# A four-layer transformer kernel: the first pair's early queries prepared inside the projection, and a bias table copied from DRAM to DRAM

### What does this kernel compute?

```python
# layer 0
q = (ln(x, g_in) @ Wq) * scale                  # 16 heads, one shared key and value head
sim = q @ k.T + attn_bias                       # plus a null key; causal mask, key mask
out = ln((softmax(sim) @ v) @ Wo, g_out)
# layer 2
q = l2norm(q) * q_scale;  k = l2norm(k) * k_scale
sim = q @ k.T * SCALE + rel_pos_bias            # rel_pos_bias: a small network over the 2n-1 distances
x = x + layer0(x); x = x + moe1(x); x = x + layer2(x); x = x + moe3(x)
```

### Which lines change?

The table now lies where the projection does not write. Setup stores it once to DRAM (`table_rows`), waits for that, and starts a second DMA that copies it 128 times from DRAM to `bias_table`. The projection of layer 0 no longer waits for `bias_table`; layer 2 does. `split` and the pair's norm factors (`pair_rq`) move to an address that the projection can write. Inside the projection, once the eighth of 16 tiles is read, GpSimd prepares the first four query positions (eight tiles over both batches) of pair 0. At the head of attention GpSimd then makes the second operand first, and prepares the other positions after it.

```diff
 # setup_phase, SyncE
-            sp.dma_start(bias_table[:, :, :], table[:, :].unsqueeze(1).to_broadcast([HEADS, P, POS])).then_inc(keep["table_stored"], 16)
+            sp.dma_start(table_rows[:, :], table[:, :]).then_inc(keep["table_stored"], 16)
+            sp.wait_ge(keep["table_stored"], 16)
+            sp.dma_start(bias_table[:, :, :], table_rows[:, :].unsqueeze(1).to_broadcast([HEADS, P, POS])).then_inc(keep["table_stored"], 16)
 # project_phase
-        @block.sync
-        def _(sp):
-            sp.wait_ge(keep["table_stored"], 16)
+        EARLY = 8
+        early_cuts = [(slice(2 * i, 2 * i + 4), slice(2 * at, 2 * at + 4)) for i, at in ((0, 0), (6, 2))]
 # project_phase, GpSimd, after its memsets
+            qh = q_sb[:, 0, :].rearrange("p (h n d) -> p h n d", h=2, d=DH)
+            split = big["split"]
+            parts = [(qh[:, :, n, :], to) for n, to in early_cuts]
+            if cosine:
+                rq = big["pair_rq"]
                 pool.wait_ge(var_ready, norms + asked)
+                for n, to in early_cuts:
+                    last = nc.gpsimd.tensor_tensor(rq[:, :, n], big["rq"][:, 0:2, n], half[:, 0:8].rearrange("p (h n) -> p h n", h=2), ALU.pow)
+                last.then_inc(rstd_ready, 1)
...
+            pool.wait_ge(q_read, EARLY + 2)
+            for src, to in parts:
+                last = nc.gpsimd.tensor_copy(split[:, :, to, 0:DH], src)
+            link.then(last)
+            for src, to in parts:
+                last = nc.gpsimd.tensor_tensor(split[:, :, to, DH:P], src, split[:, :, to, 0:DH].bitcast(F32), ALU.subtract)
+            link.did(last)
 # attend_phase, GpSimd
-            prepare(0, 0)
+            pool.sem_inc(split_ready, 1)
+            pool.sem_inc(pool_did, steps)
             nulls(0, 0)
-            nulls(0, 1)
+            if cosine:
+                nc.gpsimd.tensor_tensor(rq[:, :, 4:12], big["rq"][:, 0:2, 4:12],
+                                        keep["minus_half"][:, 0:16].rearrange("p (h n) -> p h n", h=2), ALU.pow).then_inc(pool_did, 1)
             cut_bias(0, 0)
-            pool.wait_ge(t_ready, NE + PRE)
-            prepare(0, 1)
             second_operand(3)
             second_operand(0)
+            pool.wait_ge(t_ready, NE + PRE)
+            prepare(0, 1, cosine)
+            nulls(0, 1)
```

More of the change, by code:

```diff
@@ L49 @@
 KB = 1024
-HEADS_AT, TEMPS_AT, PHASE_AT, QB_AT, LATE_AT = 0, 86 * KB + 512, 96 * KB, 159 * KB, 175 * KB
+HEADS_AT, TEMPS_AT, PHASE_AT, TABLE_AT, QB_AT, LATE_AT = 0, 86 * KB + 512, 96 * KB, 154 * KB, 159 * KB, 175 * KB
 class Core:
@@ L186, in scale_weights, with setup_phase @@
     link.then(nc.vector.tensor_reduce(wkv[:, c, KV:KV + HEADS], heads(prod[:, :]), AX.X, ALU.add))
-def setup_phase(nc, a, keep, bias_table, ahead):
+def setup_phase(nc, a, keep, bias_table, table_rows, ahead):
     with ExitStack() as stack:
@@ L427, in project_phase @@
         kss, krs = core.sb("kss", [P, TILES]), core.sb("krs", [P, TILES])
-        assert core.at <= QB_AT
+        first_q = core.sb("first_q", [P, 2, QTILES, DH]) if cosine else None
+        assert core.at <= TABLE_AT
         qb = big["qb"]
@@ L433, in project_phase @@
         var_ready, rstd_ready = keep["var_ready"], keep["rstd_ready"].sem
-        asked = (known < TILES) + cosine
+        asked = (known < TILES) + 2 * cosine
         norms = keep["rstd_ready"].expect(asked) - asked
@@ L468, in _ @@
                 pool.wait_ge(cleared, 4)
-                pool.wait_ge(var_ready, norms + asked)
-                nc.gpsimd.tensor_tensor(krs[:, :], kss[:, :], half[:, 0:TILES], ALU.pow).then_inc(rstd_ready, 1)
+                pool.wait_ge(var_ready, norms + asked - 1)
+                nc.gpsimd.tensor_tensor(krs[:, :], kss[:, :], half[:, 0:TILES], ALU.pow).then_inc(rstd_ready, 1)
+            pool.wait_ge(cleared, 4)
+            link = Chain(pool, keep["pool_did"])
+            qh = q_sb[:, 0, :].rearrange("p (h n d) -> p h n d", h=2, d=DH)
[3 more added lines that the diff above has]
+                rq = big["pair_rq"]
+                pool.wait_ge(var_ready, norms + asked)
+                for n, to in early_cuts:
+                    last = nc.gpsimd.tensor_tensor(rq[:, :, n], big["rq"][:, 0:2, n], half[:, 0:8].rearrange("p (h n) -> p h n", h=2), ALU.pow)
+                last.then_inc(rstd_ready, 1)
+                pool.wait_ge(rstd_ready, norms + asked)
+                pool.wait_ge(q_read, EARLY + 2)
+                for n, to in early_cuts:
+                    last = nc.gpsimd.tensor_tensor(first_q[:, :, to, :], qh[:, :, n, :],
+                                                   rq[:, :, n].unsqueeze(3).to_broadcast([P, 2, 4, DH]), ALU.mult)
+                link.then(last)
+                parts = [(first_q[:, :, :, :], slice(0, QTILES))]
+            pool.wait_ge(q_read, EARLY + 2)
+            for src, to in parts:
+                last = nc.gpsimd.tensor_copy(split[:, :, to, 0:DH], src)
+            link.then(last)
+            for src, to in parts:
+                last = nc.gpsimd.tensor_tensor(split[:, :, to, DH:P], src, split[:, :, to, 0:DH].bitcast(F32), ALU.subtract)
+            link.did(last)
         @block.vector
@@ L492, in query_norms, with floor_norms @@
                                             ALU.add).then_inc(sq_read, 1)
+            def floor_norms(seen, cuts):
+                dve.wait_ge(sq_read, seen + 2)
+                for n in cuts:
+                    last = nc.vector.tensor_scalar(big["rq"][:, :, n], big["rq"][:, :, n], NORM_EPS2, None, ALU.max)
+                return last
             k_raw = kv[:, :, 0:DH]
@@ L506, in keys_split @@
                 if cosine:
-                    dve.wait_ge(rstd_ready, norms + asked)
+                    dve.wait_ge(rstd_ready, norms + asked - 1)
                     link.then(nc.vector.tensor_tensor(kf[:, :, :], kf[:, :, :], krs[:, :].unsqueeze(2).to_broadcast([P, TILES, DH]), ALU.mult))
@@ L565, in _ @@
                 query_norms(k)
+                if cosine and k == EARLY - 1:
+                    floor_norms(EARLY, [n for n, to in early_cuts]).then_inc(var_ready, 1)
                 if k in K_AT:
@@ L568, in _ @@
             if cosine:
-                dve.wait_ge(sq_read, TILES + 2)
-                link.then(nc.vector.tensor_scalar(big["rq"][:, :, :], big["rq"][:, :, :], NORM_EPS2, None, ALU.max))
+                floor_norms(TILES, (slice(4, 12),))
             dve.wait_ge(link.sem, link.n)
@@ L689, in attend_phase @@
     with ExitStack() as stack:
-        core = Core(nc, stack, f"attend{l}", TEMPS_AT)
-        split = core.sb("split", [P, 2, QTILES, P], F32R)
+        core = Core(nc, stack, f"attend{l}", big["temps_at"])
+        split, rq = big["split"], big["pair_rq"]
         qa = [core.sb(f"qa{j}", [P, TOKENS], F32R) for j in range(2)]
@@ L702, in attend_phase @@
             WIDTHS = (SEQ, 6 * P)
-            qf, rq = core.sb("qf", [P, 2, QTILES, DH]), core.sb("rq", [P, 2, NQ])
+            qf = core.sb("qf", [P, 2, QTILES, DH])
             bias = [keep["square"][:, :].rearrange("p (a k) -> p a k", a=2), core.sb("bias1", [P, 2, WIDTHS[1]])]
@@ L826, in _ @@
             if cosine:
-                sp.wait_ge(keep["table_stored"], 16)
+                sp.wait_ge(keep["table_stored"], 32)
             load_bias(0, 0)
@@ L865, in _, with prepare @@
             steps = 3 if cosine else 2
-            def prepare(c, f):
+            def prepare(c, f, powered=False):
                 qh = q_sb[:, bass.ds(c, 1), :].rearrange("p o (h n d) -> p (o h) n d", h=2, d=DH)
@@ L877, in prepare @@
                                                 ALU.pow).then_inc(pool_did, 1)
-                    else:
+                    elif not powered:
                         pool.sem_inc(pool_did, 1)
@@ L1729, in build @@
     bias_table = nc.dram_tensor("bias_table", [HEADS, P, POS], F32, kind="Internal").ap()
+    table_rows = nc.dram_tensor("table_rows", [HEADS, POS], F32, kind="Internal").ap()
     scratch = nc.dram_tensor("scratch", [2, NQ, P], F32, kind="Internal").ap()
@@ L1767, in layer_tiles @@
             assert core.at <= TEMPS_AT
+            core.at = TEMPS_AT
+            big["split"], big["pair_rq"] = core.sb("split", [P, 2, QTILES, P], F32R), core.sb("pair_rq", [P, 2, NQ])
+            assert core.at <= PHASE_AT
+            big["temps_at"] = core.at
             core.at = QB_AT
@@ L1773, in build @@
         big = layer_tiles(0)
[L1774 to L1777, removed]
+        projection_tiles(0, LATE_AT)
+        keep["table"] = Core(nc, stack, "early", TABLE_AT).sb("table", [HEADS, POS])
+        assert TABLE_AT + POS * 4 <= QB_AT
+        setup_phase(nc, a, keep, bias_table, table_rows, lambda sp: load_projection(nc, a, sp, keep, 0, False))
         project_phase(nc, keep, big, 0, False, TILES)
```

### Where does the old version spend its time?

How to read it: one execution, slowest core, us unless ns; L and a number is a source line. 1 busy time by engine, 2 the same in 40 slices (tenths; PEclk the granted TensorE clock), 3 DMA queues, 4 the chain that set the end, 5 groups by cost and what they waited for, 6 DMA issues and landing times. The chain is left out here.

```text
span 1872.4 us, 35723 instructions
## 1 busy us (share of the span) xinstructions
PE 1622.7 (87%) x12252; PEld 1325.2 (71%) x12252; DVE 1170.8 (63%) x2734; ACT 889.8 (48%) x1944; POOL 482.3 (26%) x467
## 2 busy tenths in 40 slices
PE   2594999999999998889869679999999999888898
PEld 2342877887778777777755368887888787777776
DVE  5721666666666625777877356666666664557776
ACT  1222666666666622322213356666666664222222
POOL 1302334333333211300002243444434430120000
PEclk9796999999999998999988889999999999989999
DMA  3497233233333320000000101111111112200000
GB/s 92 47 101 130 82 95 94 93 95 91 96 89 97 90 81 28 28 1 1 1 1 1 39 23 37 56 44 52 40 51 45 51 40 60 74 0 12 12 9 15
DMA packets 53164, 98.00 MB, mean 52 GB/s; under 512 B 5826, under 2 KB 32082, under 8 KB 53076
## 3 DMA queue, kind: packets, MB, share of 16 engines
q1 hardware_dynamic: 53076, 96.84, 20.1%
HBM read 85.03 MB, written 11.80 MB: 52 GB/s over the span
## 5 line engine op out<-in xcount | busy, mean ns | idle before, releaser
L1192 DVE CUSTOM_DVE_ANT_0 attend_sim<-attend_s,attend_bias,attend_ns 128x384 f32<-128x384 f32 (+7 forms) x384 | 312.1, 813 | 258.4 <-PE attend_s L1006 181.5
L1129 ACT ACTIVATE attend_sim<-attend_sim,attend_nmax 128x1024 f32<-128x1024 f32 (+7 forms) x512 | 395.3, 774 | 49.6 <-DVE attend_nmax L1192 40.9
L1013 PE MATMUL attend_t<-keep_ident,attend_sim 128*128 128x128 f32 x2304 | 343.5, 276 | 26.1 <-ACT attend_sim L1129 22.6
L1013 PEld LDWEIGHTS attend_t<-keep_ident,attend_sim 128*128 128x128 f32 x2304 | 267.5, 141 | 91.9 <-ACT attend_sim L1129 63.9
L1124 ACT ACTIVATE attend_pt<-attend_t 128x512 f32<-128x512 f32 (+3 forms) x384 | 188.0, 490 | 265.3 <-PE attend_t L1013 263.2
L1006 PE MATMUL attend_s<-layer_ka,attend_qa 128*128 128x512 f32 (+2 forms) x768 | 274.3, 411 | 35.8 <-DVE attend_nmax L1192 22.7
L1047 PE MATMUL attend_o<-attend_pt,layer_v 128*64 128x128 f32 x4608 | 281.3, 276 | 7.9 <-DVE attend_pt L1170 6.2
L1047 PEld LDWEIGHTS attend_o<-attend_pt,layer_v 128*64 128x64 f32 x4608 | 251.4, 137 | 30.7 <-issue 30.7
L1006 PE MATMUL attend_s<-layer_kb,layer_qb 128*128 128x512 f32 (+2 forms) x768 | 227.2, 350 | 0.0
L1170 DVE COPY attend_pt<-attend_t 128x512 f32<-128x512 f32 (+3 forms) x384 | 211.6, 551 | 4.3 <-PE attend_t L1013 3.1
L1006 PEld LDWEIGHTS attend_s<-layer_ka,attend_qa 128*128 128x128 f32 x768 | 126.1, 191 | 79.2 <-DVE attend_nmax L1192 42.3
(11 more groups left out here) (223 smaller groups left out, 2528.8 us busy)
## 6 DMA issues: line engine op xcount, KB each, us to landing
attend_rows<-scratch SPq DMA_DIRECT2D x32, 512.0 KB
bias_table<-early_table SPq DMA_DIRECT2D x1, 9216.0 KB, 95.6
attend_bias<-in_fside_16xSxS SPq DMA_DIRECT2D x8, 1024.0 KB, 6.2
keep_square<-bias_table SPq DMA_DIRECT2D x8, 1024.0 KB, 5.0
attend_bias<-in_fside_16xSxS SPq DMA_DIRECT2D x8, 896.0 KB, 5.2
attend_bias<-in_fside_16xSxS SPq DMA_DIRECT2D x8, 768.0 KB, 6.1
attend_bias<-bias_table SPq DMA_DIRECT2D x8, 768.0 KB, 4.3
attend_bias<-in_fside_16xSxS SPq DMA_DIRECT2D x8, 640.0 KB, 4.4
```

Source lines behind the costliest of these rows:

```text
L1013: last = nc.tensor.transpose(t_ps[slot_of(g)][:, u * P:(u + 1) * P], sim[m % RING][:, (first + u) * P:(first + u + 1) * P], ident[:, :])
L1129: nc.scalar.activation(sim[m % RING][:, 0:width], sim[m % RING][:, 0:width], ACT.Exp, bias=nmax[:, t:t + 1], scale=-1.0, accum_out=rsum[:, ...
L1192: nc.vector.tensor_tensor_reduce(sim[m % RING][:, 0:width], s_ps[short][:, 0:width], tile, -1.0, ns0[:, t:t + 1], ALU.add, ALU.min, nmax[: ...
```

### How long did it take before?

| | |
|---|---|
| median of 3 runs | 1868.68 us (1867.57 to 1869.18) |
| profiled execution, its own time | 1874.2 us |
| its span | 1872.4 us |
| TensorE matmul busy | 1622.7 us (87%) |
| VectorE busy | 1170.8 us (63%) |
| ScalarE busy | 889.8 us (48%) |
| GpSimd busy | 482.3 us (26%) |
| SyncE's wait for the table's DMA | 94.4 us |

### What was predicted before the run?

TensorE, which sets the pace later, was taken to stand idle at each attention head, so time saved there reaches the end: 1868.7 - 15.3 (layer 0) - 15.2 (layer 2) + 0.5, about 1838.7 us, range 1832 to 1851.

### Faster or slower?

Change in run time: -1.5%.

The changed kernel takes 1839.37 us, median of 4 runs (1837.51 to 1843.14), where the kernel before took 1868.93 us (4 runs, 1867.57 to 1869.51): a ratio of 0.9845, 95% interval 0.9828 to 0.9862, which is 29 us with an interval of 25.8 to 32.1.

What follows compares the result with a forecast made beforehand.

Steps and rivals of the forecast that it cites:

- 0.5 us allowed for a loss: Second job's query turn, some 7.8 us after the first score: the late preparation must be ready, 0.5 us allowed.
- a copy of the table from DRAM is done before attention opens: Layer 0's table DMA: copying from DRAM takes an estimated 45 to 80 us and ends before attention opens.
- layer 0 opens near 155.1 us: Layer 0's attention: opens near 155.1 us instead of 167.0, without the 14.5 us idle wait for the table DMA.
- the allowed 2.5: Setup: the small store and a second DMA issue add about 2.5 us that setup waits for.
- layer 0's first score follows 8.7 us after the opening: Layer 0's head: bias load 6 us, cut 1.4, second operand 1.2; first score near 163.8 instead of 179.1, 15.3 us gained.
- layer 2 gains 15.2 us: Layer 2's head: only null scores, about 3.5 us of power and second operand remain; first score 1071.3 instead of 1086.5.
- GpSimd's early work hides beside the projection's queries: Projection: its queries are bound by TensorE, so GpSimd's early preparation there hides.
- The way to a slower kernel that was named: Layer 0: first bias loads queue behind a 130 us DRAM copy, kernel near 1887 us; slower given 0.04.
- a copy at the old 95.6 us: Layer 0: a copy this slow would cost most of the layer's gain, kernel near 1850 us.

Runs made afterwards that it cites:

- the four experiments: Table's part alone, 0.9949; preparation and order alone, 0.9884; changed kernel, table from SBUF without wait, 0.9864; changed kernel, old attention order, 0.9895; ratios to the kernel before.

### Why was the prediction right?

The main cause: at the head of both attention phases TensorE waited, in layer 0 first for a DMA that the projection block waited for (14.5 us with every engine idle) and then for GpSimd's preparation of queries and operands, in layer 2 for that preparation alone. With the change the first score comes 13.4 us earlier in layer 0, counted from the table's issue, and 4.98 us after the opening instead of 20.79 in layer 2, 15.8 us less; the sum, 29.2 us, is close to the measured 29 us (25.8 to 32.1). With the table's part alone the kernel gained 9.6 us, with the preparation and its order alone 21.7 us, so within their intervals the parts add. The forecast was 1838.7 us, the measured time 1839.37. That they agree to 0.7 us is partly luck: layer 0 gained 1.9 us less than forecast and layer 2's head 0.6 more, 0.5 us allowed for a loss was not lost, and layer 2's projection, left out of the sum, was 1.8 us shorter in the traces.

Point by point:

- That a copy of the table from DRAM is done before attention opens: right, but mis-sized. It was put at 45 to 80 us and took 33.9 (278 GB/s). The argument that reading from 16 partitions of SBUF holds the old copy down, and not the writing of DRAM, rested on a store of 512 KB in 2.9 us; the faster copy shows that writing DRAM allows 278 GB/s. The Trainium skill, page "SBUF — State Buffer", section "Door 1: The DMA port swizzle (why `[64,N]` ≈ `[32,N]`)", measures 104 GB/s at 1 MiB for partitions 0 to 15, which reach 4 of 16 ports, and 328 GB/s for all 128. The trace of before agrees with the first figure (98.7 GB/s); no run here spread the table over more partitions, so the ports themselves were not tested.
- That layer 0 opens near 155.1 us: it opened at 157.5. Setup's added store and issue cost 1.9 us, below the allowed 2.5: from the table's first issue to the projection's first instruction the trace has 3.28 us instead of 1.35. Setup itself ended 0.85 us later in this trace; over all six traces the table's first issue lies between 69.77 and 73.06 us, so this is not put down to the change. The step that failed was to leave the projection's own length as it was: from its first normalisation to its last query move it took 81.9 us instead of 79.9. In the trace of the changed kernel four 144-column matmuls took 1.16 us together until 89.30 us and 0.65 from there, 13.9 us into the phase, where the granted clock rises from 0.50 to 1.00. Before, it rises 8.9 us into the phase. In the four experiments it rises after 11.1, 11.4, 12.9 and 13.3 us, and the length is 80.7, 80.9, 81.4 and 81.6 us, in the same order. So the length moves with the moment at which the higher clock is granted. The faster copy does not decide it: the three kernels with it have 80.7 to 81.9 us, the three with the table straight from SBUF 79.9 to 81.4, though a small share of it is not excluded. Why that moment moves is open.
- That layer 0's first score follows 8.7 us after the opening, with bias load, cut and second operand in a row: 9.08 us, as the bias landed 6.5 us after the opening and not 6. Gain of layer 0, forecast at 15.3 us: 13.4.
- That layer 2 gains 15.2 us: 15.8. The power of half the norm factors, put at 3.5 us, took 2.90 (16 columns, where 32 took 5.43).
- That GpSimd's early work hides beside the projection's queries: TensorE stayed busy 47.17 of 48.00 us there in layer 0, and layer 2's projection did not become longer with it (82.8 us, where 84.6 before).
- That the preparation of the other positions, now behind the first score, might cost 0.5 us when TensorE turns these queries: this turn began 7.82 us after the first score in layer 2 and 7.84 in layer 0, where the kernel before had 7.83 and 7.84. Nothing was lost there.
- The way to a slower kernel that was named, bias loads behind a copy in flight, is real: with the table straight from SBUF and no wait, the first score came 18.2 us after the opening instead of 9.1. It did not happen because the copy from DRAM was done over 48 us before the opening. It was forecast that a copy at the old 95.6 us would leave the kernel near 1850 us, with most of layer 0's gain lost (by the working that gave 1887 us for a copy of 130 us it would be about 1853). The run with the table straight from SBUF lost half of it, 6.7 of 13.4 us, and was 25.5 us faster than before, since it also saves the small store and opens earlier.

The Trainium skill, page "DMA: Bandwidth & Descriptors", section "Two DMAs through the same engine are not ordered", says that within one queue of one DMA engine descriptors start in order, but are pipelined. The trace of the kernel with the table straight from SBUF agrees: the bias loads, issued by SyncE like the copy, landed only after the rate had risen from 107 to 366 GB/s.

### What carries over to other kernels?

At the head of a phase, follow the chain from the opening to the first instruction of the busiest engine, and take from it what the phase before could have done beside a bound engine, and what is not needed until later. A wait that only keeps a buffer alive can often be dropped by moving the buffer and copying its few bytes elsewhere first; but look where the transfer ends, as the loads issued here behind a large transfer in flight waited for it. The gains at the heads of phases added here, and each can be checked by itself from opening to first score, which is far more exact than the kernel's time: layer 2's head took 20.79 us in both traces with the old preparation and 4.98 or 4.99 in the three with the new preparation and order. What moves outside the heads, as the granted clock did in the projections, has to be read beside them. A single profile does not show a change of a few us in the whole: from layer 0's first score to layer 2's projection the changed kernel took 797.8 us and the one with the old order in attention 802.7, with almost the same code there.

### What did the runs show of the hardware?

- Reading a 72 KB table 128 times over from DRAM was 2.8 times as fast as reading it from 16 partitions of SBUF: 33.9 us against 95.6, for the same 9,216 KB written. The first store and its wait cost 1.9 us.
- With the copy of 9,216 KB from SBUF in flight, four DMA issues held SyncE for 10.65 us instead of 2.51.
- The moment at which TensorE's higher clock was granted went with the length of layer 0's projection: granted 8.9 us into the phase, it was 79.9 us long; granted after 13.9 us, 81.9 us long, and the four other traces lie between in the same order.
